# Four constant rows: one 4 KB line spread by TensorE in place of a broadcast load, with a split weight product, six more dummy products and new lists

## The diff under test

The four rows are loaded as one line of 4 KB into one partition, and TensorE spreads them with a column of ones: two products (set_rows) and a third inside set_wo, where the output bias now starts the accumulation. ScalarE copies two of the rows out of PSUM, VectorE the third with its factor 0.5. set_att is split by its contracted half, so other steps can stand between. keep_busy has seven entries in place of four, 21 dummies in place of 15. The lists of all engines are new; among others the row and adjacency loads stand ahead of the folded weights, and set_key_bias moves from the head of VectorE's list to the middle.

```diff
 ORDER = {
-    "PE": [("keep_busy", 0), ("keep_busy", 1), ("set_att", 0), ("gram", 0), ("set_vec", 0), ("keep_busy", 2),
-        ("keep_busy", 3), ("gram_turn", 0), ("gram", 1), ("att_v", 0), ("gram_turn", 1), ("set_down", 0), ("gram", 2),
-        ("att_v", 1), ("set_wo", 0), ("att_t", 0), ("att_t", 1), ("gram", 3), ("att_scores", 0), ("gram_turn", 2),
...
+    "PE": [("keep_busy", 0), ("keep_busy", 1), ("keep_busy", 4), ("keep_busy", 2), ("set_rows", 0), ("gram", 0),
+        ("set_att", 0), ("set_att", 1), ("set_vec", 0), ("keep_busy", 3), ("gram_turn", 0), ("keep_busy", 5),
+        ("gram", 1), ("gram", 2), ("keep_busy", 6), ("set_down", 0), ("att_v", 0), ("gram_turn", 1), ("set_wo", 0),
+        ("att_v", 1), ("att_t", 0), ("gram", 3), ("att_t", 1), ("att_scores", 0), ("gram_turn", 2), ("att_scores", 1),
...
-    "SP": [("load_bv3", 0), ("load_folded", 0), ("load_adjT", 0), ("load_folded", 1), ("load_adjT", 1),
-        ("load_Wv0T", 0), ("load_xT", 0), ("load_xT", 1), ("load_WdownT", 0), ("load_adjT", 2), ("load_adjT", 3),
-        ("load_xT", 2), ("load_WoT", 0), ("load_xT", 3), ("load_rows", 0), ("load_W2", 0), ("load_x", 0),
...
+    "SP": [("load_bv3", 0), ("load_rows", 0), ("load_adjT", 0), ("load_adjT", 1), ("load_folded", 0),
+        ("load_folded", 1), ("load_adjT", 2), ("load_adjT", 3), ("load_Wv0T", 0), ("load_xT", 0), ("load_WdownT", 0),
+        ("load_xT", 1), ("load_WoT", 0), ("load_W2", 0), ("load_xT", 2), ("load_xT", 3), ("load_x", 0), ("load_x", 1),
...
+        row_line = sb("row_line", [1, len(ROWS) * D])
...
             def load_rows(s):
-                sp.dma_start(rows[:], A["rows"].partition_broadcast(P)).then_inc(rows_in, 16)
+                sp.dma_start(row_line[:], A["rows"].rearrange("(o r) d -> o (r d)", o=1)).then_inc(rows_in, 16)
...
             def keep_busy(s):
                 pe.wait_ge(fill_ready, 1)
-                for _ in range(6 if s == 0 else 3):
-                    mm(bank(0, 0), fill[:, 0:P], fill[:])
-
-
-            def set_att(s):
+                for _ in range((6, 3, 3, 3, 2, 2, 2)[s]):
+                    mm(bank(NS - 1, 0) if s > 3 else bank(0, 0), fill[:, 0:P], fill[:])
+
+
+            def set_att(o):
                 pe.wait_ge(column_ready, 1)
-                for o in range(C):
-                    pe.wait_ge(folded_in[o], 16)
-                    for m in range(C):
-                        last = mm(bank(NS - 2, m)[:, 0:D + 2], wk0[:, o, chunk(m)], wq0[:, o, :], o, C)
+                pe.wait_ge(folded_in[o], 16)
+                for m in range(C):
+                    last = mm(bank(NS - 2, m)[:, 0:D + 2], wk0[:, o, chunk(m)], wq0[:, o, :], o, C)
                 last.then_inc(att_mm, 1)
...
+            def set_rows(s):
+                pe.wait_ge(rows_in, 16)
+                pe.wait_ge(ones_ready, 1)
+                mm(bank(1, 0), ones[0:1, :], row_line[:, 0:2 * D])
+                mm(bank(NS - 1, 1)[:, D:2 * D], ones[0:1, :], row_line[:, 2 * D:3 * D]).then_inc(rows_mm, 1)
+
             def set_wo(s):
                 pe.wait_ge(landed["WoT"], 16)
                 pe.wait_ge(reps_ready, 1)
+                pe.wait_ge(half_ready, 1)
+                mm(bank(NS - 1, 1)[:, 0:D], ones[0:1, :], row_line[:, 3 * D:4 * D], 0, C + 1)
                 for o in range(C):
-                    last = mm(bank(NS - 1, 1)[:, 0:D], reps[:, rep_bv + o, :], w_o[:, o, :], o, C)
+                    last = mm(bank(NS - 1, 1)[:, 0:D], reps[:, rep_bv + o, :], w_o[:, o, :], o + 1, C + 1)
                 last.then_inc(wo_mm, 1)
...
+            def set_rows(s):
+                act.wait_ge(rows_mm, 1)
+                act.copy(rows[:, 0:2, :], halves(1, 0)).then_inc(rows_ready, 1)
...
+            def set_half(s):
+                dve.wait_ge(rows_mm, 1)
+                dve.tensor_scalar(r_b2, bank(NS - 1, 1)[:, D:2 * D], 0.5, None, ALU.mult).then_inc(half_ready, 1)
+
             def set_wo(s):
-                dve.wait_ge(rows_in, 16)
-                dve.tensor_scalar(r_b2, r_b2, 0.5, None, ALU.mult).then_inc(half_ready, 1)
                 dve.wait_ge(wo_mm, 1)
-                dve.tensor_tensor(r_o, r_o, bank(NS - 1, 1)[:, 0:D], ALU.add).then_inc(wo_ready, 1)
+                dve.tensor_copy(r_o, bank(NS - 1, 1)[:, 0:D]).then_inc(wo_ready, 1)
```

More of the change, by code:

```diff
@@ L73 @@
 ORDER = {
-    "PE": [("keep_busy", 0), ("keep_busy", 1), ("set_att", 0), ("gram", 0), ("set_vec", 0), ("keep_busy", 2),
-        ("keep_busy", 3), ("gram_turn", 0), ("gram", 1), ("att_v", 0), ("gram_turn", 1), ("set_down", 0), ("gram", 2),
-        ("att_v", 1), ("set_wo", 0), ("att_t", 0), ("att_t", 1), ("gram", 3), ("att_scores", 0), ("gram_turn", 2),
-        ("att_scores", 1), ("gram_turn", 3), ("att_v", 2), ("att_v", 3), ("att_out_high", 0), ("att_out_high", 1),
-        ("att_out", 0), ("att_out", 1), ("att_t", 2), ("att_t", 3), ("att_scores", 2), ("att_scores", 3),
-        ("gcn_ax", 0), ("gcn_ax", 1), ("gcn_1_high", 0), ("att_out_high", 2), ("gcn_1", 0), ("att_out", 2),
[6 rows of a table removed]
[L86 to L94, removed]
[9 rows of a table removed]
@@ L104 @@
[L104 to L107, removed]
[11 rows of a table removed]
-        ("hyper_down", 1), ("hyper_down", 2), ("hyper_y", 1), ("rest_WoT", 0), ("hyper_x", 3), ("hyper_y", 2),
[18 rows of a table removed]
@@ L138 @@
-    "ACT": [("high_att", 0), ("x_high", 0), ("high_Wv0T", 0), ("x_high", 1), ("gram_turn", 0), ("adj_high", 0),
-        ("gram_turn", 1), ("att_v", 0), ("v0_high", 0), ("x_high", 2), ("att_v", 1), ("v0_high", 1), ("x_high", 3),
-        ("att_t", 0), ("att_t", 1), ("att_exp", 0), ("gram_turn", 2), ("att_exp", 1), ("gram_turn", 3),
-        ("adj_high", 1), ("high_W1", 0), ("e0_high", 0), ("e0_high", 1), ("adj_high", 2), ("att_v", 2), ("att_v", 3),
-        ("v0_high", 2), ("high_W2", 0), ("high_W3", 0), ("att_t", 2), ("att_t", 3), ("att_exp", 2), ("att_exp", 3),
[8 rows of a table removed]
-        ("squares0", 2), ("squares1", 2), ("mha_xt", 0), ("gm_high", 3), ("mha_q", 0), ("y2_high", 1), ("hyper_x", 3),
[9 rows of a table removed]
@@ L161 @@
-    "POOL": [("x_rest", 0), ("x_rest", 1), ("x_rest", 2), ("x_rest", 3), ("v0_rest", 0), ("v0_rest", 1),
[4 rows of a table removed]
-        ("adj_rest", 3), ("x1_stats", 1), ("x1_stats", 2), ("hyper_down", 0), ("gm_rest", 0), ("gm_rest", 1),
[7 rows of a table removed]
+    "PE": [("keep_busy", 0), ("keep_busy", 1), ("keep_busy", 4), ("keep_busy", 2), ("set_rows", 0), ("gram", 0),
+        ("set_att", 0), ("set_att", 1), ("set_vec", 0), ("keep_busy", 3), ("gram_turn", 0), ("keep_busy", 5),
+        ("gram", 1), ("gram", 2), ("keep_busy", 6), ("set_down", 0), ("att_v", 0), ("gram_turn", 1), ("set_wo", 0),
+        ("att_v", 1), ("att_t", 0), ("gram", 3), ("att_t", 1), ("att_scores", 0), ("gram_turn", 2), ("att_scores", 1),
+        ("gram_turn", 3), ("att_v", 2), ("att_v", 3), ("att_out_high", 0), ("att_out_high", 1), ("att_out", 0),
+        ("att_out", 1), ("att_t", 2), ("att_t", 3), ("att_scores", 2), ("att_scores", 3), ("gcn_ax", 0),
[8 rows of a table added]
+        ("hyper_x", 1), ("hyper_x", 2), ("gcn_3a_high", 3), ("gcn_3a", 3), ("hyper_up_high", 1), ("hyper_up_high", 2),
+        ("hyper_up01", 1), ("hyper_up23", 1), ("hyper_out_high", 0), ("hyper_out", 0), ("hyper_up01", 2),
+        ("hyper_up23", 2), ("hyper_down_high", 1), ("hyper_down", 1), ("hyper_down_high", 2), ("hyper_down", 2),
+        ("mha_xt", 0), ("hyper_x", 3), ("hyper_square", 1), ("mha_qk_high", 0), ("hyper_square", 2), ("mha_qk01", 0),
+        ("mha_qk23", 0), ("mha_v", 0), ("hyper_out_high", 1), ("hyper_out", 1), ("hyper_up_high", 3),
+        ("hyper_up01", 3), ("hyper_up23", 3), ("mha_scores0", 0), ("mha_xt", 1), ("hyper_down_high", 3),
+        ("mha_scores1", 0), ("hyper_out_high", 2), ("mha_qk_high", 1), ("mha_qk01", 1), ("hyper_out", 2),
[10 rows of a table added]
@@ new lines @@
+    "DVE": [("set_bias", 0), ("set_rep", 0), ("set_reps", 0), ("incidence", 0), ("incidence", 1), ("degrees", 0),
+        ("gram_scale", 0), ("incidence", 2), ("set_column", 0), ("set_half", 0), ("rest_att", 0), ("set_vec", 0),
+        ("rest_Wv0T", 0), ("degrees", 1), ("degrees", 2), ("gram_scale", 1), ("gram_scale", 2), ("set_down", 0),
+        ("rest_W1", 0), ("incidence", 3), ("set_wo", 0), ("degrees", 3), ("gram_scale", 3), ("att_exp", 0),
[11 rows of a table added]
+        ("square_sum", 2), ("mha_xt", 0), ("hyper_down", 1), ("hyper_down", 2), ("hyper_y", 1), ("hyper_y", 2),
[18 rows of a table added]
@@ new lines @@
+    "ACT": [("adj_high", 0), ("adj_high", 1), ("set_rows", 0), ("high_att", 0), ("high_Wv0T", 0), ("gram_turn", 0),
+        ("x_high", 0), ("x_high", 1), ("att_v", 0), ("gram_turn", 1), ("high_W1", 0), ("x_high", 2), ("x_high", 3),
+        ("att_v", 1), ("v0_high", 0), ("high_W2", 0), ("att_t", 0), ("att_t", 1), ("v0_high", 1), ("att_exp", 0),
+        ("gram_turn", 2), ("att_exp", 1), ("high_W3", 0), ("gram_turn", 3), ("e0_high", 0), ("adj_high", 2),
```

(35 more changed lines are left out.)

## The computation

```python
x = layernorm(x + L0(x, adj, Wq, bq, Wk, bk, Wv, bv))  # weight = adj * exp(q k^T), divided by its row sum; weight @ v
x = layernorm(x + L1(x, adj, W1, b1, W2, b2, W3, b3))  # three graph convolutions: adj @ (x W) + b, two relus
x = layernorm(x + L2(x, adj, W1, b1, gamma, beta, W2, b2))  # two hypergraph convolutions, a layer norm between
x = layernorm(x + L3(x, adj, adj, Wq, bq, Wk, bk, Wv, bv, Wo, bo))  # attention with 8 heads, output projection
```

## The kernel as it stood

| | before |
|---|---|
| time, median of 2 runs | 152.06 us (152.0 to 152.11) |
| the profiled execution's own time | 151.92 us |
| its span, slowest core (core 2) | 150.1 us |
| spans of all cores | 147.4 to 150.1 us |
| mean granted TensorE clock, core 0 / core 2 | 0.994 / 0.980 |
| TensorE (PE) busy | 141.4 us, 94% of the span |
| VectorE (DVE) busy | 126.7 us, 84% |
| ScalarE (ACT) busy | 112.5 us, 75% |
| GpSimd (POOL) busy | 89.2 us, 59% |

### Profiler output for the unedited kernel

The page is one execution under the profiler, slowest core; times in us unless marked ns, Lnnn a source line. Parts: engine busy times, 40 slices in busy tenths (PEclk is TensorE's granted clock), DMA queues, the critical chain, the costliest instruction groups (busy, mean ns, idle before and its releaser), DMA issues.

```text
span 150.1 us, 3293 instructions; the slowest of 8 cores (147.4 to 150.1 us)
## 1 busy us (share of the span) xinstructions
PE 141.4 (94%) x1183; PEld 131.3 (87%) x1183; DVE 126.7 (84%) x341; ACT 112.5 (75%) x329; POOL 89.2 (59%) x97
## 2 busy tenths in 40 slices
PE   5899999999999999999999999899999999989970
PEld 4588999999999999999999999689889789757860
DVE  6768997297797796699979798798998999999994
ACT  3043685976769987977789259799999999999530
POOL 2016358791997215594999239894589469352541
PEclk9999998888999999999999999999999999999999
DMA  4899998100000010120001000000000000200023
GB/s 99 165 314 343 283 303 282 39 0 7 0 0 0 4 35 0 26 52 1 0 0 39 0 0 0 4 2 0 0 4 0 0 4 0 72 2 4 32 73 105
DMA packets 5184, 8.61 MB, mean 57 GB/s; under 512 B 688, under 2 KB 2992, under 8 KB 5168
## 3 DMA queue, kind: packets, MB, share of 16 engines
q1 hardware_dynamic: 5168, 8.41, 18.7%
HBM read 7.36 MB, written 1.05 MB: 56 GB/s over the span
## 4 chain that ended last, share of the span: by engine, by line
PE 75%; DVE 13%; DMA 4%; POOL 2%; issue 2%; ACT 2%; SPq 1%; DVEq 0%
PE ps L421 66%; DMA folded<-in_weights 4%; PE ps L735 3%; DVE pr L1181 2%; PE ps L766 2%; DVE mx L1187 2%; PE ps L676 1%; DVE x L1129 1%; DVE st L1120 1%; POOL f_rest L1286 1%; DVE var L1124 1%; DVE x L1172 1%; PE ps L761 1%; DVE y L1166 1%; POOL x L1290 1%
## 5 line engine op out<-in xcount | busy, mean ns | idle before, releaser
L948 ACT ACTIVATE pr<-pr,mx 128x128 f32<-128x128 f32 x64 | 24.9, 404 | 0.2 <-DVE mx L1187 0.2
L1290 POOL TENSOR_TENSOR x<-x,rows 128x512 f32<-128x512 f32 x16 | 20.6, 1291 | 3.8 <-PE ps L421 3.8
L1335 POOL TENSOR_TENSOR pr<-pr,den 128x512 f32<-128x512 f32 x14 | 14.5, 1044 | 11.0 <-DVE den L1192 11.0
L1135 DVE TENSOR_TENSOR z_rest<-ps,z_high 128x512 fp32r<-128x512 f32 x16 | 10.8, 687 | 4.5 <-ACT ps L901 2.0
L1280 POOL TENSOR_TENSOR xT_rest<-xT,xT_high 128x512 fp32r<-128x512 f32 x4 | 5.8, 1446 | 14.6 <-ACT xT_high L844 14.6
L1129 DVE TENSOR_SCALAR x<-x,st,rstd 128x256 f32<-128x256 f32 x24 | 11.7, 532 | 2.3 <-POOL rstd L1322 2.1
L1322 POOL TENSOR_TENSOR rstd<-var,neg_half 128x2 f32<-128x2 f32 x12 | 9.2, 771 | 7.2 <-DVE var L1124 6.6
L948 ACT ACTIVATION_READ_ACCUMULATOR pr<-pr,mx 128x1 f32 x64 | 12.9, 202 | 0.0
L1317 POOL TENSOR_TENSOR up_rest<-upT,up_high 128x512 fp32r<-128x512 f32 x8 | 10.5, 1322 | 2.7 <-ACT upT L915 2.6
L1181 DVE SCALAR_TENSOR_TENSOR pr<-ps,adjB 128x512 f32<-128x512 f32 x16 | 10.5, 679 | 0.3 <-PE ps L421 0.2
L1187 DVE TENSOR_REDUCE mx<-pr 128x4 f32<-128x512 f32 x16 | 10.5, 674 | 0.1
(11 more groups left out here) (215 smaller groups left out, 541.1 us busy)
## 6 DMA issues: line engine op xcount, KB each, us to landing
split<-in_weights SPq DMA_DIRECT2D x4, 512.0 KB, 12.2
xT<-in_xT SPq DMA_DIRECT2D x4, 256.0 KB, 6.8
x<-in_x SPq DMA_DIRECT2D x4, 256.0 KB, 13.9
out_x<-x SPq DMA_DIRECT2D x8, 128.0 KB, 1.8
split<-in_weights SPq DMA_DIRECT2D x1, 516.0 KB, 7.3
folded<-in_weights SPq DMA_DIRECT2D x2, 256.0 KB, 4.3
adjT<-in_adjT SPq DMA_DIRECT2D x4, 128.0 KB, 6.6
split<-in_weights SPq DMA_DIRECT2D x2, 256.0 KB, 10.4
```

What stands on the lines that cost most here:

```text
L948: act.activation(pr[s][:, b, k, :], pr[s][:, b, k, :], ACT.Exp, bias=mx[s][:, b, k:k + 1], accum_out=den[s][:, b, 0, k:k + 1]).then_inc(ex ...
L1135: dve.tensor_tensor(part_rest[s][:], halves(s, k), part[s][:], ALU.subtract).then_inc(done, 1)
L1290: pool.tensor_tensor(t[s][:], t[s][:], row.unsqueeze(1).broadcast_to([P, GB, D]), ALU.add).then_inc(done, 1)
L1335: pool.tensor_tensor(pr[s][:, b, heads], pr[s][:, b, heads], den[s][:, b, 1, heads].unsqueeze(2).broadcast_to([P, HB, P]), ALU.mult).then_ ...
```

## Forecast, written ahead of the run

TensorE was taken to bound the kernel where the change acts: 152.06 + 1.8 (early stage, net) - 0.8 (clock) - 0.7 (later lists) = 152.4 us; predicted 152.3 us, range 149.8 to 154.6.

## Timing with the edit

Slower: a run takes 0.88% more time than it did.

| | before | after |
|---|---|---|
| time, median | 152.06 us (151.2 to 152.84) | 153.37 us (153.15 to 153.53) |
| ratio, 95% interval | | 1.0088 (1.0068 to 1.0108) |
| profiled execution's span, all cores | 147.4 to 150.1 us | 150.5 to 151.7 us |
| first product of the stream work (value product), median of cores | 12.6 us | 16.3 us |
| first attention-score product, median of cores | 22.3 us | 24.8 us |

What follows compares the result with a forecast made beforehand.

Steps and rivals of the forecast that it cites:

- The row products: Early on TensorE: fp32 products of 0.24 us per 128x256 unit, four units per 1,024-column row, estimated to add 0.95 us.
- The dummies: Early on TensorE: six more add at least 1.6 us; five partly fill the wait for weights, taking off 0.8 us.
- the broadcast load: 512 KB, landing after 10.4 us behind a full queue; nothing on TensorE waited for it, so removing it gives nothing directly.
- The clock: At 24 to 36 us, slowest core granted 0.81: a steadier start may remove the dip on some cores, counted -0.8 us.
- The reordered lists: Behind 36 us, mostly in the tail: later lists reorder waits summing to about 6 us, counted as -0.7 us.
- way to slower: Dip stays or spreads, reordered tail gains nothing, dummies at cold 0.47 us each: 155.3 us; chance of slower 0.10.

## Review

### Why the prediction was right about "no change by 2%" and wrong in its steps

The forecast was 152.3 us (149.8 to 154.6); measured 153.37 us, slower by 0.9%. The main cause of the slowdown is what was added to TensorE ahead of the first attention scores, in a list that has no slack there: that product starts 2.5 us later (24.8 against 22.3 us, medians of the cores), and from there to the end every core needs 126.1 to 126.2 us, whether it starts at 24.4 or at 25.5 us. Two kinds of products were added: three fp32 "row products", which spread the constant rows, and six "dummies", products whose result nobody reads. Each kind was made smaller or left out by itself. With the row products in one pass instead of fp32, 1.28 us less of TensorE's time, the kernel took 152.38 in place of 153.38 us on one chip. Without the six dummies the first score product came 0.6 us earlier, and the kernel took 152.59 us on another chip.

- The row products were estimated at 0.95 us. They took 2.11 us (1.49 and 0.62 us). This is the first step that failed: "1.89 us for eight" was divided by eight, but the eight are instructions, two for each fp32 product, so 256 columns cost twice what I took, and 1,024 columns about 1.9 us by that same row. The Trainium skill, page "FP8 and Floating Point Precision", section "TensorE Precision Notes", says that true FP32 goes through the array in four passes; the trace has three to four times a one-pass product: from start to start 0.39 us per 256 columns for the four fp32 products that fold the down bias, 0.50 us for the first row products (768 columns in 1.49 us), and 0.12 us for the one-pass products of 258 columns.
- The dummies were taken at 1.6 us or more, less 0.8 us for a wait for weights that they fill, so 0.8 us net. Taken out, they gave back 0.6 us at the first score product. The size was nearly right, the reason only in part. Two of them fill a wait for VectorE: without them the gram product behind starts no earlier. And the slow first microseconds of TensorE are spent on dummies instead of real products: six more dummies at the head of the kernel before cost 0.4 us although they ran 1.39 us on the core shown, because the eight folded-weight instructions behind them shrank from 2.81 to 1.74 us.
- That nothing on TensorE waited for the broadcast load, so that its going gives nothing directly, held for the lists before. In the new lists it would not: with the broadcast put back behind the last xT load, a gram product waited 2.0 us on four cores, the clock fell to 0.50 on two of them, and the kernel took 154.4 to 155.8 us.
- The clock: I counted 0.8 us for a dip that might go. It went from all cores, and on the two cores that had it longest the stretch from the first score product to the end had been 127.5 us, against 125.7 us on the two cores of the same kernel that kept 1.00: the dip had cost 1.8 us there. So the term was too small. But it is no merit of the change that can be shown: on two other chips the kernel before had no such long dip, by the mean clock of its cores, and took 150.7 to 150.8 us, while the changed kernel took 153.4 us on both chips it ran on. On the one other chip that ran both, the loss is 1.8% (1.35 to 2.32%). The changed kernel without its six added dummies also kept its clock, but it ran only on a chip where the kernel before did so too.
- The reordered lists were counted at -0.7 us. From the first score product to the end the changed kernel takes 126.2 us, and the kernel before 125.7 us on the two cores without a dip: +0.5 us. The kernel before with six more dummies takes 125.6 to 125.9 us on all eight cores, so it may be 0.3 us. The gain did not come, and this step had the wrong sign.

On the slowest core of each trace the parts add up: its first score product starts 2.9 us later (22.6 to 25.5 us) and its rest is 1.3 us shorter (127.5 to 126.2 us, 0.5 us more work less the 1.8 us of the dip), which makes +1.6 us, as do the profiled executions (151.92 to 153.49 us). The medians of all executions differ by 1.31 us. That the forecast came within 1.1 us is in part luck, as its wrong terms cancelled: the cost of the row products and of the lists was taken 1.2 us too low each, and the gain from the clock 1.0 us too low. It was luck too that the kernel before had its dip on this chip, as against an undisturbed one the loss is close to 2%. The forecast's way to slower, 155.3 us, does not follow from its terms either: six dummies at 0.47 us, 0.95 us for the row products and 0.8 us off for the wait give 155.0 us.

Open: why the dip came on one chip only, and whether the change would prevent it there; what the broadcast would cost at another place in the load list; how the 0.5 us behind the scores divides; and what the row products and the new order cost each alone, as neither the kernel before with the row products only nor the old order with the rest of the change was run.

### What to carry to other kernels

Before pricing a product from a row of the profile, count its instructions against the loop in the source: an fp32 product is two of them and costs three to four times a one-pass one. In an engine's list without gaps, a small preparation is paid for at the end, except for what fills a wait or speeds up what follows; and taking away a load that nobody waits for gains nothing directly, though putting it back in a reordered list can make somebody wait. Compare two kernels on cores with the same granted clock, from a common marker product to the end; it splits a later start from a slower rest in one subtraction. At the head of the kernel use a marker behind the first dummies, as these alone differ by more than 1 us from core to core.

### What the runs showed of the hardware

- TensorE's first products ran slow while the record says 1.00: nine dummies of 512 columns at 0.44 us each, and on one core the next six at 0.23 us. How long this lasted differed by core: the 14 dummies at the head of the changed kernel took 5.0 us on the quickest core of its trace and 6.2 us on the slowest, which so became the core that ended last. The Trainium skill, page "TensorE: Matmul & The Clock Gate", section "What's actually happening", names 1.2 GHz as the level of an idle TensorE and 2.4 GHz once it has been busy; 512 columns in 0.44 and 0.23 us fit these, so here the durations tell what the PEclk line does not.
- There were two kinds of lowered clock. After a wait of 2.0 us, with the broadcast back in the new lists, it was 0.50 for some 3 us (half speed, the lower level) on two cores, while two others kept 1.00 after the same wait. In the kernel before it was a steady 0.81 for about 14 us on cores 2 and 3, with no wait just ahead of it, 0.81 for about 6 us on cores 4 to 7, and 1.00 on cores 0 and 1.
